# A decoder layer's expert block: the second layer as 32x32 products at sixteen array positions

## The edit

The experts are regrouped on the host so that the four quads of a "set" of 16 experts have their results side by side. The first layer's product is the same in size; its relu becomes one instruction over the whole 128 x 128 block. The second layer multiplies only the diagonal 32 x 32 blocks, each with 256 columns: the sixteen products of a set stand at the sixteen 32 x 32 positions of the array, the row position a being the expert's place in its quad, and the column position q the quad. The results of two sets fill four banks. There are two halves of 256 columns; of each pair of sets in the first half VectorE evicts one half and ScalarE the other, in two instructions each; ScalarE evicts all of the second half. The transposes are of 64 columns in place of 16. Weights of the second layer are loaded in pairs of quads (256 KB), and stores are issued by SyncE in place of ScalarE. The zeroing of `inner` is dropped.

```diff
+    PARTS, SETS = 2, QUADS // Q
+    PAIRS = SETS // 2
+    WIDTH = D // PARTS
+    FIRST, MORE = experts.F1_FIRST, experts.F1_MORE
+    LATE, LAST = FIRST + MORE, FIRST + MORE + TILES
+    HOME, F2_PAIRS = experts.F2_HOME, QUADS // 2
+    SPLIT_RING, F2_RING = 4, 13
...
-    PIECE = 16
...
+    PIECE = 64
+    PIECES = WIDTH // PIECE
+    EVICTED = WIDTH // 2
...
+        by_set = wide[:].rearrange("p (c q j h m l g) -> p c q j h m l g", c=C, q=Q, j=PAIRS, h=2, m=2, l=2)
...
+        AREA = QUADS * WIDTH
+        y = [experts.y[:, at:at + AREA].rearrange("p (n r) -> p n r", r=QUADS) for at in (AREA, 0)]
...
+        SECOND_OVER = F2_PAIRS - HOME
+        f2_turn = lambda part, pair: pair - HOME if part == 0 else SECOND_OVER + pair
+        def f2_at(part, pair):
+            if part == 0:
+                return experts.f2[:, pair] if pair < HOME else flat(f1_at(pair - HOME))
+            over = SECOND_OVER + pair
+            if over < LATE:
+                return flat(f1_at(over))
+            if pair < LATE - SECOND_OVER + HOME:
+                return experts.f2[:, pair - (LATE - SECOND_OVER)]
+            return flat(f1_last[:, pair - (LATE - SECOND_OVER + HOME)])
+        lower = ctx.enter_context(nc.psum_tensor("ff_lower", [P, Q, 512], F32))
+        upper = ctx.enter_context(nc.psum_tensor("ff_upper", [P, Q, 512], F32))
+        ps_m = [lower[:, 0], lower[:, 1]]
+        ps_d = [lower[:, 2], lower[:, 3], upper[:, 0]]
+        ps_f = [upper[:, 1], upper[:, 2], upper[:, 3]]
+        def banks_of(part, j):
+            return lower if part == 0 or j % 2 == 1 else upper
...
+            sp.wait_ge(d_full, TILES * C)
+            for i in range(LAST, QUADS):
+                sp.dma_start(f1_at(i), w["f1"][i]).then_inc(last_loaded[i - LAST], 16)
+            for pair in range(HOME, F2_PAIRS):
+                sp.wait_ge(f_full, hidden_at(pair - HOME) + 1)
+                load_f2(0, pair)
+            for pair in range(F2_PAIRS):
+                over = SECOND_OVER + pair
+                if over < LATE:
+                    sp.wait_ge(f_full, hidden_at(over) + 1)
+                elif pair < LATE - SECOND_OVER + HOME:
+                    sp.wait_ge(y_full, (pair - (LATE - SECOND_OVER)) // Q + 1)
+                else:
+                    sp.wait_ge(f_full, hidden_at(LAST + pair - (LATE - SECOND_OVER + HOME)) + 1)
+                load_f2(1, pair)
...
-            pool.wait_ge(m_full, logits_at(B - 1) + 1)
-            nc.gpsimd.memset(inner[:], 0.0).then_inc(cleared, 1)
...
+                m, q = divmod(i, Q)
                 for k in range(C):
-                    mm = nc.tensor.matmul(out[:, 0:P], f1_at(q)[:, k, :], taken[:, k, :, q, :],
+                    mm = nc.tensor.matmul(out[:, 0:P], f1_at(i)[:, k, :],
+                                          by_set[:, k, q, m // 2, :, m % 2].rearrange("p h l g -> p h (l g)"),
                                           start=(k == 0), stop=(k == C - 1))
                 mm.then_inc(f_full, 1)
...
-            def outer_layer(m):
-                part, q, some = OUTER[m]
-                if m in EARLY:
-                    pe.wait_ge(early_loaded[(m - EARLY[0]) // 2], 16)
-                elif m >= F2_RING:
-                    pe.wait_ge(f2_loaded[turn_of(m) % F2_RING], 16 * (turn_of(m) // F2_RING))
-                u = hidden_at(q + some - 1)
-                pe.wait_ge(f_free[u % 3], u // 3 + 1)
-                out = dispatch_bank(outer_at(m))
-                for i in range(some):
-                    columns = slice(i * WIDTHS[part], (i + 1) * WIDTHS[part])
-                    mm = nc.tensor.matmul(out[:, columns], inner[:, q + i, :], f2_at(m)[:, columns],
-                                          start=True, stop=True)
-                mm.then_inc(d_full, 1)
+            def outer_layer(part, m):
+                j = m // 2
+                out = banks_of(part, j)
+                if m % 2 == 0:
+                    if part == 0 and j == 0:
+                        for u in (logits_at(B - 1) - 1, logits_at(B - 1)):
+                            pe.wait_ge(m_free[u % 2], u // 2 + 1)
+                    elif part == 0 or j == 1:
+                        pe.wait_ge(y_taken_v, 2 * (PAIRS if part else j))
+                        pe.wait_ge(y_taken_s, 2 * (PAIRS if part else j))
+                    elif j >= 2:
+                        pe.wait_ge(y_taken_s, 2 * PAIRS + 4 * (j - 1))
+                for q in range(Q):
+                    i = m * Q + q
+                    if part == 0:
+                        u = hidden_at(i)
+                        pe.wait_ge(f_free[u % 3], u // 3 + 1)
+                    if q % 2 == 0 and not (part == 0 and i // 2 < HOME):
+                        turn = f2_turn(part, i // 2)
+                        pe.wait_ge(f2_loaded[turn % F2_RING], 16 * (turn // F2_RING + 1))
+                    at = i % 2 * WIDTH
+                    for a in range(Q):
+                        mine = slice(a * F, (a + 1) * F)
+                        mm = nc.tensor.matmul(out[q * GROUPS:(q + 1) * GROUPS, a, m % 2 * WIDTH:(m % 2 + 1) * WIDTH],
+                                              inner[mine, i, a * GROUPS:(a + 1) * GROUPS],
+                                              f2_at(part, i // 2)[mine, at:at + WIDTH], start=True, stop=True)
+                if m % 2 == 1:
+                    mm.then_inc(y_full, 1)
...
-            inner_layer(0)
-            inner_layer(1)
-            for q in range(QUADS):
-                if q + 2 < QUADS:
-                    inner_layer(q + 2)
-                outer_layer(q)
-            for m in range(QUADS, len(OUTER)):
-                outer_layer(m)
-            for v in range(HALVES * TILES):
-                half, n = divmod(v, TILES)
+            for m in range(SETS):
+                for q in range(Q):
+                    inner_layer(m * Q + q)
+                if m > 0:
+                    outer_layer(0, m - 1)
+            outer_layer(0, SETS - 1)
+            for m in range(SETS):
+                outer_layer(1, m)
...
+        def evict(copy, part, j, h, e):
+            columns = slice(e * EVICTED, (e + 1) * EVICTED)
+            r = (2 * j + h) * Q
+            return copy(y[part][:, columns, r:r + Q].rearrange("p n (m l) -> p n m l", m=2),
+                        banks_of(part, j)[:, 2 * h:2 * h + 2, :].rearrange("p l (m n) -> p n m l", m=2)[:, columns])
...
-            for q in range(QUADS):
-                u = outer_at(q)
-                dve.wait_ge(d_full, u + 1)
-                nc.vector.tensor_copy(y[0][:, :, q], ps_d[u % 3][:, 0:WIDTHS[0]]).then_inc(d_free[u % 3], 1)
-            def turn(part, pieces):
-                for u in range(outer_at(OUTER_END[part]) - 3, outer_at(OUTER_END[part])):
-                    dve.wait_ge(d_free[u % 3], u // 3 + 1)
-                for i in pieces:
-                    at = COLUMNS[part].start + i * PIECE
+            for j in range(PAIRS):
+                dve.wait_ge(y_full, j + 1)
+                for e in range(2):
+                    evict(nc.vector.tensor_copy, 0, j, 0, e).then_inc(y_taken_v, 1)
+            def add_sums(v):
+                part, n = divmod(v, TILES)
+                first, end, _ = COMBINED[part]
+                dve.wait_ge(c_full, v + 1)
+                sums = x_rows[:, n, first:end]
+                nc.vector.tensor_tensor(sums, sums, upper[:, v % Q, 0:end - first], ALU.add).then_inc(c_free[v % Q], 1)
+            dve.wait_ge(y_taken_v, 2 * PAIRS)
+            for part in range(PARTS):
+                dve.wait_ge(y_taken_s, (2 if part == 0 else 6) * PAIRS)
+                for i in range(PIECES):
+                    at = part * WIDTH + i * PIECE
                     nc.vector.transpose(rows[:, :, at:at + PIECE, :].rearrange("p h d e -> p d h e"),
-                                        y[part][:, i * PIECE:(i + 1) * PIECE, :]
-                                        ).then_inc(rows_ready, 1)
-            for part in range(PARTS - 1):
-                turn(part, range(PIECES[part]))
-            for v in range(HALVES * TILES):
-                u = combine_at(v)
-                if v < TILES:
-                    turn(PARTS - 1, range(v * PIECES[-1] // TILES, (v + 1) * PIECES[-1] // TILES))
-                half, n = divmod(v, TILES)
-                dve.wait_ge(f_full, u + 1)
-                sums = x_rows[:, n, half_of(half)]
-                nc.vector.tensor_tensor(sums, sums, ps_f[u % 3][:, 0:HALF], ALU.add).then_inc(f_free[u % 3], 1)
+                                        y[part][:, i * PIECE:(i + 1) * PIECE, :]).then_inc(rows_ready, 1)
+                    if part == 1:
+                        for v in range(i * TILES // PIECES, (i + 1) * TILES // PIECES):
+                            add_sums(v)
+            for v in range(TILES, OUTS):
+                add_sums(v)
...
-            act.wait_ge(cleared, 1)
-            for q in range(QUADS):
-                u = hidden_at(q)
+            def activate(i):
```

(131 more changed lines are left out.)

53 lines of the change are left out of this document (18 added, 35 removed).

## The program it belongs to

```python
def _L0_ffn_ref(x, controller, f1, bias, f2):          # the part that the change acts in
    B, L, d = x.shape                                   # 2 x 512 x 512 on each core
    t = controller.shape[1]                             # 32 experts, 4 sets of each, size 32
    grouped = x.reshape(B, L // t, t, d)
    logits = jnp.einsum('bgtd,des->bgtes', grouped, controller)
    logits = logits + jnp.linspace(0.0, 1e-06, t).reshape(t, 1, 1)
    perm = (logits == jnp.max(logits, axis=-3, keepdims=True)).astype(x.dtype)
    dispatched = jnp.einsum('bgtd,bgtes->bgesd', grouped, perm)
    inner = jax.nn.relu(jnp.einsum('bgesd,desf->bgesf', dispatched, f1) + bias)
    intermediate = jnp.einsum('bgesf,esfd->bgesd', inner, f2)
    return jnp.einsum('bgesd,bgtes->bgtd', intermediate, perm).reshape(B, L, d)

x = x + _L0_attn_ref(_layernorm(x), Wq, bq, Wk, bk, Wv, bv, rel_emb)        # softmax attention with relative bias
x = x + _L0_xattn_ref(ctx_1024, ctx_1024, _layernorm(x), fm_w, fm_b, fc_w, fc_b)
x = x + _L0_ffn_ref(_layernorm(x), controller, f1, bias, f2)
```

## Where the time went without the edit

| what | us |
|---|---|
| time before, median of 3 runs (516.49 to 517.7) | 517.05 |
| span of the profiled execution, slowest core (all: 506.6 to 513.6) | 513.6 |
| busy: TensorE, its weight loads | 448.5, 332.9 |
| busy: VectorE, ScalarE, GpSimd | 313.8, 315.1, 93.6 |
| chain: first product of the first layer starts | 438.33 |
| chain: last product of the second layer's first half ends | 481.64 |
| last of the second layer's other half starts | 495.78 |
| granted clock, 440 to 500 us; 503.9 to 506.4 us | 1.00; 0.50 |

### One profiled run, no edit

One profiled execution on the slowest core, in us unless ns is written; L12 is line 12 of the kernel. 1 busy time (PEld: TensorE's weight loads), 2 busy tenths in 40 slices (PEclk: granted clock), 3 DMA queues, 4 the chain that ended last, 5 costly groups with the idle time before them and its releaser, 6 DMA issues. The chain is left out here.

```text
span 513.6 us, 8877 instructions; the slowest of 8 cores (506.6 to 513.6 us)
## 1 busy us (share of the span) xinstructions
PE 448.5 (87%) x2968; PEld 332.9 (65%) x2968; DVE 313.8 (61%) x688; ACT 315.1 (61%) x898; POOL 93.6 (18%) x90
## 2 busy tenths in 40 slices
PE   4869999989989899998956889888799678999994
PEld 3648886647565757775344557776676455899972
DVE  3655568677767778787548424556632646344795
ACT  2424558777859677977559636664541344888750
POOL 1520200021011001001109313444310434000000
PEclk9669999999999999999986989999999979999998
DMA  8449901864475264700060825000000022489424
GB/s 195 152 98 254 199 7 44 190 171 111 111 196 148 60 158 121 160 3 0 0 202 6 215 76 165 1 1 2 2 0 1 20 83 82 102 217 225 114 72 135
DMA packets 41692, 52.63 MB, mean 102 GB/s; under 512 B 5695, under 2 KB 25279, under 8 KB 41647
## 3 DMA queue, kind: packets, MB, share of 16 engines
q1 hardware_dynamic: 39343, 49.96, 38.6%
q10 hardware_dynamic: 2304, 2.10, 1.2%
HBM read 33.17 MB, written 2.10 MB: 69 GB/s over the span
## 5 line engine op out<-in xcount | busy, mean ns | idle before, releaser
L620 ACT ACTIVATE sa_prob<-sa_prob,sa_top 128x512 f32<-128x512 f32 x128 | 92.1, 721 | 49.8 <-DVE sa_top L532 48.6
L532 DVE CUSTOM_DVE_ANT_0 sa_prob<-sa_ps_s,sa_bias 128x512 f32<-128x512 f32 x128 | 85.5, 687 | 22.2 <-PE sa_ps_s L344 12.1
L354 PEld LDWEIGHTS sa_ps_t<-shared_ident,sa_prob 128*128 128x128 f32 x512 | 59.8, 140 | 37.3 <-ACT sa_prob L620 26.8
L354 PE MATMUL sa_ps_t<-shared_ident,sa_prob 128*128 128x128 f32 x512 | 77.9, 276 | 2.6 <-ACT shared_y L470 2.5
L1083 ACT ACTIVATE ca_prob<-ca_ps_s,ca_ntop 128x120 f32<-128x120 f32 x128 | 44.4, 360 | 39.6 <-DVE ca_ntop L1009 38.5
L344 PE MATMUL sa_ps_s<-sa_stack 128*128 128x512 f32 x128 | 60.4, 474 | 1.8 <-DVE sa_top L532 1.8
L470 DVE COPY shared_y<-sa_ps_t 128x512 f32<-128x512 f32 x62 | 42.7, 689 | 17.9 <-PE sa_ps_t L354 17.6
L936 PE MATMUL ca_ps_m<-ca_fc_split,ca_oT 128*128 128x512 f32 x192 | 50.1, 419 | 1.6 <-ACT shared_y L1069 1.6
L844 POOL TENSOR_TENSOR ca_prob<-ca_prob,ca_rtotal 128x480 f32<-128x480 f32 x32 | 35.3, 1106 | 68.4 <-DVE ca_rtotal L1015 68.4
L318 PE MATMUL sa_ps_m<-early_xT_high,sa_w_parts 128*128 128x512 f32 x128 | 41.8, 409 | 5.7 <-DVE sa_split L505 4.1
L936 PEld LDWEIGHTS ca_ps_m<-ca_fc_split,ca_oT 128*128 128x128 f32 x192 | 37.8, 200 | 12.0 <-ACT shared_y L1069 1.9
(11 more groups left out here) (136 smaller groups left out, 812.8 us busy)
## 6 DMA issues: line engine op xcount, KB each, us to landing
sa_stack<-sa_split SPq DMA_DIRECT2D x128, 128.0 KB, 2.4
sa_bias<-in_skewed SPq DMA_DIRECT2D x16, 448.0 KB, 7.3
late_f<-in_f SPq DMA_DIRECT2D x48, 128.0 KB, 3.7
shared_y<-in_f SPq DMA_DIRECT2D x24, 256.0 KB, 5.0
late_f<-in_f SPq DMA_DIRECT2D x16, 256.0 KB, 6.0
ca_fc<-in_fc SPq DMA_DIRECT2D x1, 2048.0 KB, 11.0
out<-tokens ACTq DMA_DIRECT2D x16, 128.0 KB, 1.9
tokens<-in_x SPq DMA_DIRECT2D x4, 256.0 KB, 3.7
```

The lines of the kernel that those rows point to most:

```text
L354: tr = nc.tensor.transpose(ps_t[m % 3][:, t * P:(t + 1) * P], prob[:, h % PROBS, t, j * P:(j + 1) * P], ident[:])
L532: nc.vector.tensor_tensor_reduce(prob[:, hh % PROBS, t, :], ps_s[n % 3][:], bias[:, h % BIASES, off:off + L], -1.0, -LOWEST, ALU.add, ALU.min,
L620: nc.scalar.activation(tile, tile, ACT.Exp, bias=top[:, n % (2 * T):n % (2 * T) + 1], scale=-1.0, accum_out=total[:, cc, t, a:a + 1]).then ...
```

## Forecast, written ahead of the run

TensorE was taken to bound the first half (28.4 + 8 + 5.2 = 41.6 us in place of 43.3), VectorE the tail. Sum: 517.05 - 1.7 - 0.5, a little more gain likely; forecast 514.6 us, range 509.5 to 519.5.

## Measured

Change in run time: -0.64%.

The changed kernel takes 513.61 us (median of 6 runs, 511.81 to 514.77) against 517.02 us before (6 runs, 515.72 to 517.7): a ratio of 0.9936, 95% interval 0.9912 to 0.996. It is 3.4 us faster.

What follows compares the result with a forecast made beforehand.

Steps and rivals of the forecast that it cites:

- The products, 1.0 us a set predicted: Second layer's first half on TensorE: a set costs 0.64 to 1.4 us, taken as 1.0, 8 us in all, saving 5.8.
- The strongest way to a slower kernel: Sixteen-position products don't overlap, a set costs 1.7 us or more, time about 520 us; chance of slower by over 0.2%: 0.23.
- The first layer, held at 28.4 us: First layer's products on TensorE: time stays at 32 x 0.89 = 28.4 us.
- The new wait, three times 1.7 us predicted: Between pairs of sets TensorE waits for ScalarE's relu (0.35 us) and two copies (0.59 each): three times 1.7, 5.2 us.
- One relu per quad brings nothing by itself: First layer's relus, 279 ns a block, run beside TensorE; one per quad only frees ScalarE, with no gain by itself.
- The tail up to the last combining, 0.5 us less predicted: VectorE's transposes, 18.7 us, bound the tail; larger pieces save perhaps 1.3 us, a wait costs 0.8: 0.5 us less.
- The wait of 0.8 us for ScalarE's evictions: In the tail VectorE waits some 0.8 us for ScalarE's sixteen second-half evictions, 9.4 us, about as long as VectorE's first-half transposes.
- The last combining, taken as unchanged: Last combining steps on TensorE: stay at 5.39 us, partly at the lower clock.
- The end, taken as unchanged: Stores at the kernel's end: they stay as before, no gain or loss.

## Looking back

### Why the prediction was right in its sum, and which of its terms missed

Forecast were 514.6 us and a gain of 2.4 us; measured were 513.61 us and 3.4 us. The first half was bound by TensorE and the stage behind it by VectorE, as foreseen, but several terms were off and the changes in the last combining and at the end were not in the sum; they partly cancelled.

**The main cause.** The second layer's first half stood on TensorE's path with 32 x 0.43 = 13.8 us. There each of 32 quads of experts multiplied all 128 rows; at sixteen array positions it takes eight times 0.73 us = 5.8 us, 8 us less. Only 1.4 us of that (2.0 us at full clock) shows up at the start of the transposes, because two things take it back. TensorE waits three times 1.47 us for ScalarE to evict the previous pair of sets: with these copies issued two relus earlier, the stage from the first product to the first transpose took 37.2 us in place of 42.1 (44.1 before the change), and the stretch from its start to the end of the core 65.6 us in place of 69.8 (74.6 before). And the first layer got slower, 32 records in 3.77 us where four quads took 3.56, some 1.5 us in all. The rest of the gain came from behind the products: 1.8 us between the first transpose and the last combining, and 1.7 us at the end. The last combining lost 1.2 us again.

**The products, 1.0 us a set predicted, 0.73 measured.** The size was taken from the spacing of weight loads of another kind of product, 20 to 44 ns, which made 0.64 to 1.4 us; measured were 23 ns a record. With half the columns in six sets the stage fell by 1.2 us, 0.2 us for each, so the number of records isn't all that counts. The strongest way to a slower kernel, that products at sixteen positions don't overlap, didn't come to pass. The Trainium skill (TensorEngine Tiling (Array Packing), Key Properties) says that tiles load weights and multiply in parallel; the trace agrees, with 32 records in 0.73 us that last 0.4 us each.

**The first layer, held at 28.4 us (32 x 0.89 is 28.5).** It measured about 30.0: in a run without the gaps, 7.38 us for the first two sets and 3.77 us for each of the other six. The Trainium skill (TensorEngine Tiling (Array Packing), Key Properties) says that a change of tiling mode drains the array; the 0.2 us extra behind each set agrees, though no run took the changes away. The prediction had no term for this.

**The new wait, three times 1.7 us predicted, 1.47 measured.** Right in cause and nearly in size, shown by the moved copies above. The parts that the prediction named, a relu of 0.35 us and two copies of 0.59, make 1.5 us and not 1.7. A wait did cost a little more than its gap, since the first set behind it took some 0.2 us longer: without the three, the stage was 4.9 us shorter.

**"One relu per quad brings nothing by itself".** This step failed in the changed kernel. Judged by the profile before, where ScalarE still had idle time before its relus, it seemed free. But the change shortens TensorE's time per quad to about 1.1 us, and four relus take 1.12. With four relus put back the stage took 53.4 us, 9.3 us longer than before the change, and the stretch to the end 82.2 us in place of 74.6: copies and relus stand in one queue, the gaps grow to 3.2 to 3.5 us and the clock falls to 0.50 behind them. The one relu is what makes the rest a gain. Whether it alone would have helped the kernel before wasn't tried.

**The tail up to the last combining, 0.5 us less predicted, 1.8 measured.** The eight large transposes take 2.22 us each, 17.8 in all, in place of 18.7 us. The wait of 0.8 us for ScalarE's evictions didn't come: five transposes ran back to back in 11.09 us. And VectorE no longer waits for the first combining steps, as it had twice before the change, 0.40 and 0.52 us, since these steps now come while it transposes:

```profile
496.78 0.40 issue
...
497.28 0.38 DVE tokens L1507
...
497.68 0.52 issue
498.20 0.30 DVE tokens L1507
```

(the chain before, from 496.78 us on).

**The last combining, taken as unchanged, rose by 1.2 us.** TensorE stands idle for over 4 us ahead of it, where it was 1.8 us before the change, and begins at a clock of 0.50, its lower level of 1.2 GHz. The profiled cores, before and then after (PE is TensorE; the idle time stands at the end):

```profile
503.88 5.33 PE L1401 MATMUL ff_ps_f<-ff_wide,shared_pick 128*32 128x256 f32 x64 [1.80 <-DVE ff_wide L1494]
```

```profile
503.56 6.29 PE L1433 MATMUL ff_upper<-ff_wide,shared_pick 128*32 128x256 f32 x64 [4.11 <-DVE ff_wide L1538]
```

Before the change four of the eight cores kept the clock at 1.00 through these steps and took 3.9 us; after it none did. With dummy transposes in that gap the clock read 1.00 and the steps took 3.9 us on every core in place of 5.8. The Trainium skill (TensorE: Matmul & The Clock Gate, Part 1) has idle time lower the clock to half; the trace agrees.

**The end, taken as unchanged, fell by 1.7 us.** From the last addition to the end of the core it took 4.43 us before and 2.69 after. That SyncE issues the stores instead of ScalarE explains 0.2 to 0.4 us of it: with ScalarE issuing them the changed kernel's end took 2.87 us, and with SyncE issuing them the kernel before still took 4.05. The slower combining doesn't explain it either: with the combining at full clock the end took 2.93 us. What the traces show is an interval of about 1 us in which the store queue moves almost nothing. In the kernel before it falls into the last burst, after the change earlier:

```profile
509.70:510.20 0.50, 0.00 (x0) 0.00 (x0) 0.01 (x1) 0.00 (x0) 0.00 (x0) 1.00 0.06 12
510.20:510.70 0.50, 0.00 (x0) 0.00 (x0) 0.00 (x0) 0.00 (x0) 0.00 (x0) 1.00 0.67 229
```

(Core 3 before, after its last addition's start at 509.29 us; the last column is GB/s, and four of the sixteen stores are issued only from 509.88 us on.) In the changed kernel's core 3 that interval is over 3 us ahead of the last addition at 509.91 us:

```profile
505.40:506.50 1.10, 1.10 (x16) 0.44 (x12) 0.51 (x2) 0.00 (x0) 0.00 (x0) 0.50 0.18 54
```

The interval goes with the last packet, of 16 KB, in a queue that the profile calls instruction. Core 3 before, 507.5 to 509.5 us, and after, 504 to 506 us (packets, MB, share):

```profile
q8 instruction: 1, 0.02, 5.0%
```

```profile
q8 instruction: 1, 0.02, 4.0%
```

On each of the 64 cores traced, in all eight kernels, the store that took longest to land (2.5 to 4.0 us, where most take 1.7 to 2.1) was issued between 1.8 us before and 0.3 us after that packet began. The packet began at most 1.3 us ahead of the last addition in the kernel before, with either queue; 4.2 to 5.5 us ahead in the changed kernel; and 7.2 to 8.0 us ahead with the 26 dummy transposes, where the slow store was then the fourth and no longer the eighth. So it moved when instructions were added on TensorE, and the change moved it out of the last burst. That fetching instructions is what holds the stores up is not shown, since no run moved the packet alone. The shorter end is 1.7 us of a gain of 3.4 that the forecast had no reason for, and the slower combining, unforeseen too, took 1.2 us of it back: that the sum came out so near is in part luck.

### What to carry to other kernels

An engine with idle time in the profile before is not free in the kernel after: recompute its load against the new, shorter pace, with everything that stands in its queue in order. When a ring of banks is emptied by an engine that also feeds the same stage, put the copy where its data are ready and not at the end of the batch: here two copies issued two relus earlier were worth 4.2 us over the whole stretch, more than the change itself. Give the clock a term of its own when a change lengthens TensorE's idle time ahead of its last work.

### What the runs showed of the hardware

- Sixteen products of 32x32 with 256 float32 columns took 0.73 us, and two such groups in a row 1.49 us, while a single record lasts 0.37 to 0.40 us. With 128 columns a set took 0.2 us less.
- The profile can put a wait for another engine's copy down to issue: the gaps of 1.47 us went when the copies were moved.
- After a wait of 3.5 us between products the granted clock was 0.50, and 32 records took 6.15 us in place of 3.77; after waits of 1.47 us it stayed at 1.00. After 1.8 us of idle time ahead of the last combining it fell to 0.50 on four cores and stayed at 1.00 on the other four.
- In every kernel the stores show one interval of about 1 us with little traffic, whichever queue issues them, close to a 16 KB packet of the instruction queue. Where it fell into the last burst the end of the core took 4.05 us, against 2.69 us where it came earlier, both with SyncE issuing the stores.
